# Expert layer of a perceiver block: rows by indirect DMA, biases by TensorE, weights of the highest expert asked for ahead

### Which function is being tuned?

```python
def _L0_ffn_ref(x, gate_w, gate_b, w1, b1, w2, b2):   # x: 512 tokens x 512, 8 experts, hidden 2048
    logits = jnp.einsum('bsd,de->bse', x, gate_w) + gate_b
    scores = jax.nn.softmax(logits, axis=-1)
    topk_s, topk_i = jax.lax.top_k(scores, 2)
    dispatch = jnp.einsum('bske,bsk->bse', jax.nn.one_hot(topk_i, 8), topk_s)
    xf, wf = x.reshape(-1, 512), dispatch.reshape(-1, 8)
    out = jnp.zeros_like(xf)
    for i in range(8):
        wi = wf[:, i:i + 1]
        h = jax.nn.relu(xf * wi @ w1[i] + b1[i])
        y = h @ w2[i] + b2[i]
        out = jnp.where(wi > 0, y, out)      # the higher of a token's two experts stays
    return out.reshape(x.shape)
...
x = x + _L0_xattn_ref(_layernorm(x), ctx_768, ...)    # 8192 context rows, 16 heads
x = x + _L0_attn_ref(_layernorm(x), ...)              # causal, 16 heads
x = x + _L0_ffn_ref(_layernorm(x), ...)               # the stage that the change is in
```

### What does the change do?

The routing block asks for the first half of expert 7's weights before anything else and for the second half after the normalised rows; x and the normalised rows are stored to DRAM. Tiles are numbered from the highest expert down, and expert 7 always has one. Routing now makes, by one more matmul, three small tables by tile and place: the row to read, the row to write, the weight. In the loop, GpSimd gathers rows of both DRAM copies by indirect DMA, ScalarE multiplies the gathered rows by their weight, and GpSimd writes the finished rows to the output by indirect DMA. The biases are split in high and low halves in an earlier block, and a matmul of a 0/1 matrix with the two halves opens each accumulation. ScalarE's ReLU writes the high half of the hidden rows directly from PSUM. Both weight matrices come as one array in the layout of the chunks.

```diff
@@ test_and_output
+                for b, name, n in zip(braw, ("b1", "b2"), wide_b):
+                    sp.dma_start(b[:, :], d[name].rearrange("e (q c) -> (e q) c", c=n)).then_inc(bias_in, 16)
+                sp.wait_ge(bias_low, 2)
+                for half, part in enumerate((bh, bl)):
+                    for b, b_d, n in zip(part, (s.b1_d, s.b2_d), wide_b):
+                        sp.dma_start(b_d[half].rearrange("e (q c) -> (e q) c", c=n), b[:, :].bitcast(F32))\
+                          .then_inc(s.bias_out, 16)
+                sp.wait_ge(s.bias_out, 64)
@@ feed_forward, routing block
+        def high(act, n, i, wait_free=True):
+            act.wait_ge(w_in[i], n * 16 + 16)
...
+            act.copy(wh[i % HC][:, :, :], raw[i][:, :, :]).then_inc(wh_done, 1)
+        def low(eng, n, i, done=None):
+            eng.wait_ge(wh_done, n * WC + i + 1)
+            eng.tensor_tensor(wl[i % HC][:, :, :], raw[i][:, :, :], wh[i % HC][:, :, :].bitcast(F32),
+                              ALU.subtract).then_inc(done or wl_dve, 1)
...
                 def _(sp):
+                    for i in range(HC):
+                        sp.dma_start(raw[i][:, :, :], d["w12"][E - 1, i, :, :, :]).then_inc(w_in[i], 16)
                     sp.dma_start(gw[:, :, :], d["gate_w"].rearrange("(k p) e -> p k e", p=P)).then_inc(loaded, 16)
...
+                    sp.dma_start(x_d.rearrange("(t p) c -> p t c", p=P), x[:, :, :]).then_inc(rows_out, 16)
                     sp.dma_start(iota8[:, :], d["iota"][0:E].partition_broadcast(P)).then_inc(loaded, 16)
                     sp.dma_start(iotaT[:, :], d["iota"][0:TILES].partition_broadcast(P)).then_inc(loaded, 16)
-                    sp.wait_ge(table_done, 1)
-                    e = sp.value_load(table[0:1, 0:1], min_val=0, max_val=E - 1)
-                    for i in range(WC):
-                        sp.dma_start(raw[i][:, :, :], chunk(e, i)).then_inc(w_in[i], 16)
+                    sp.wait_ge(s.ln.xn_done, 3 * NT)
+                    sp.dma_start(xn_d.rearrange("(t p) c -> p t c", p=P), xn[:, :, :]).then_inc(rows_out, 16)
+                    for i in range(HC, WC):
+                        sp.dma_start(raw[i][:, :, :], d["w12"][E - 1, i, :, :, :]).then_inc(w_in[i], 16)
+                    sp.wait_ge(rows_out, 32)
@@ tensor
-                    pe.wait_ge(loaded, 112)
+                    pe.wait_ge(loaded, 128)
...
+                    for t in range(NT):
+                        pe.wait_ge(put_done, t + 1)
+                        last = pe.matmul(ps[:, 1536:1536 + 2 * TILES], put[:, t, :],
+                                         what[:, t, :, :].rearrange("p a b -> p (a b)"),
+                                         start=(t == 0), stop=(t == NT - 1))
+                    last.then_inc(slots_made, 1)
@@ vector, in place of the scaling and splitting of xn
                     s.ln.vector_keep(dve, 2, xnT)
+                    for i in range(2):
+                        low(dve, 0, i)
                     dve.wait_ge(lg_made, 1)
...
+                    for t in range(NT):
+                        dve.tensor_scalar(put[:, t, :], iota[:, :], place[:, t:t + 1], None, ALU.is_equal)\
+                           .then_inc(put_done, 1)
+                    low(dve, 0, 2)
+                    dve.wait_ge(slots_made, 1)
+                    number = ps[:, 1536:1536 + TILES]
+                    dve.tensor_scalar(read_at[:, :], number, -1.0, 0.0, ALU.add, ALU.max).then_inc(slots_done, 1)
...
@@ expert block
-            POOL_LOW = (1, HC - 1, WC - 1)
+            POOL_LOW = (HC - 1, WC - 1)
@@ gpsimd
                     with pool.Fori(0, tiles(pool)) as it:
-                        low(it, WC - 1)
-                        b1_src, b2_src = biases(bass.ds(it + 1, 1))
-                        pool.wait_ge(hf_kept, it * HC + HC)
-                        pool.dma_start(b1[:, :], b1_src).then_inc(b1_in, 16)
-                        low(it + 1, 1)
-                        low(it + 1, HC - 1)
-                        pool.wait_ge(y_done, it + 1)
-                        pool.dma_start(b2[:, :], b2_src).then_inc(b2_in, 16)
+                        pool.tensor_copy(read_now[:, 1:2], read_at[:, bass.ds(it, 1)]).then_inc(place_now, 1)
+                        pool.tensor_copy(write_now[:, :], write_at[:, bass.ds(it, 1)]).then_inc(place_now, 1)
+                        pool.wait_ge(scaled, it + 2)
+                        pool.tensor_copy(read_now[:, 0:1], read_at[:, bass.ds(it + 1, 1)]).then_inc(place_now, 1)
+                        pool.tensor_copy(weight_now[:, :], weight[:, bass.ds(it + 1, 1)]).then_inc(place_now, 1)
+                        pool.wait_ge(place_now, it * 4 + 6)
+                        step()
+                        pool.indirect_dma_start(res[:, :], **at(x_d, 1)).then_inc(before_in, 16)
+                        pool.indirect_dma_start(xr[:, :], **at(xn_d, 0)).then_inc(rows_in, 16)
+                        low(pool, it, WC - 1, wl_pool)
+                        following = biases(bass.ds(it + 1, 1))
+                        pool.wait_ge(w2_used, it * HC + HC + 1)
+                        pool.wait_ge(bias_out, 64)
+                        load_biases(*following)
+                        pool.wait_ge(slots_done, 3)
+                        pool.wait_ge(y_done, it + 2)
+                        pool.indirect_dma_start(out, bass.IndirectOffsetOnAxis(ap=write_now[:, 0:1], axis=0), y[:, :],
+                                                None, bounds_check=T - 1, oob_is_err=False).then_inc(out_done, 16)
+                        low(pool, it + 1, HC - 1, wl_pool)
+                        pool.wait_ge(out_done, it * 16 + 16)
@@ tensor
                     def first_product(it, i):
+                        if i == 0:
+                            pe.wait_ge(b_in, it * 32 + 32)
+                        pe.matmul(bank(ps, i % 2), pick[:, :], brow[:, i * 512:i * 512 + 512], start=True, stop=False)
                         split_ready(it, i)
...
-                            if i == HC - 2:
-                                gather(it + 1)
...
-                        for t in range(NT):
-                            for i, part in enumerate((yh, yl)):
-                                last = pe.matmul(bank(ps, sc_bank[t]), permT[:, t, :], part[:, :],
-                                                 start=(i == 0), stop=(i == 1))
-                            last.then_inc(sc_made, 1)
@@ vector
-                            dve.tensor_copy(hT[0][:, part, :], hf[i % 2][:, :, :]).then_inc(hh_kept, 1)
...
-                            dve.tensor_tensor(hT[1][:, part, :], hf[i % 2][:, :, :], hT[0][:, part, :].bitcast(F32),
-                                              ALU.subtract).then_inc(hl_kept, 1)
+                            dve.scalar_tensor_tensor(hT[1][:, part, :], turned, 0.0, hT[0][:, part, :].bitcast(F32),
+                                                     ALU.max, ALU.subtract).then_inc(hl_kept, 1)
...
-                            dve.tensor_tensor(x[:, t, :], x[:, t, :], bank(ps, sc_bank[t]), ALU.add)\
-                               .then_inc(sc_added, 1)
-                        low(it + 1, 2)
+                        dve.wait_ge(before_in, it * 16 + 16)
+                        dve.wait_ge(place_now, it * 4 + 3)
+                        dve.tensor_tensor(y[:, :], bank(ps, 4), res[:, :], ALU.add).then_inc(y_done, 1)
+                        low(dve, it + 1, 2)
@@ scalar
+                    def scale(it):
+                        act.wait_ge(rows_in, it * 16 + 16)
+                        act.activation(xs[:, :], xr[:, :], ACT.Copy, scale=weight_now[:, 0:1]).then_inc(scaled, 1)
...
+                            act.activation(hT[0][:, 4 * i:4 * i + 4, :].rearrange("p q n -> p (q n)"),
+                                           bank(ps, 2 + i % 2), ACT.Relu).then_inc(hh_kept, 1)
@@ layer
-        feed_forward(s, d, x1, x1)
-                sp.dma_start(out.rearrange("(t p) c -> p t c", p=P), x1[:, :, :]).then_inc(done, 16)
+        feed_forward(s, d, x1, out)
```

More of the change, by code:

```diff
@@ L21 @@
 EPS = 1e-5
+E, HID = 8, 2048
 KB = 512
@@ L792, in test_and_output @@
         wo_in, xb_in = sem("wo_in"), sem("xb_in")
+        wide_b = (E * HID // P, E * C // P)
+        braw = [sb(f"bias_{i}", [P, n]) for i, n in enumerate(wide_b)]
+        bh = [sb(f"bias_h{i}", [P, n], F32R) for i, n in enumerate(wide_b)]
+        bl = [sb(f"bias_l{i}", [P, n], F32R) for i, n in enumerate(wide_b)]
+        bias_in, bias_high, bias_low = sem("bias_in"), sem("bias_high"), sem("bias_low")
         den_made, rec_done, div_done, o_ready, low_done, mid_done, min_done, sum_made, y_made, out_sum = \
@@ L866, in _ @@
                        .then_inc(o_ready, 1)
+                act.wait_ge(bias_in, 32)
+                for i in range(2):
+                    act.copy(bh[i][:, :], braw[i][:, :]).then_inc(bias_high, 1)
 def cross_output(s, d, oacc, x_out):
@@ L1296, in rb @@
```

(118 more changed lines are left out.)

170 lines of the change are left out of this document (67 added, 103 removed).

### What did one profiled run look like?

The page is one execution under the profiler, slowest core; times in us unless marked ns, Lnnn a source line. Parts: engine busy times, 40 slices in busy tenths (PEclk is TensorE's granted clock), DMA queues, the critical chain, the costliest instruction groups (busy, mean ns, idle before and its releaser), DMA issues. The chain is left out here.

```text
span 1330.8 us, 17811 instructions
## 1 busy us (share of the span) xinstructions
PE 1174.5 (88%) x6018; PEld 734.2 (55%) x6018; DVE 1109.1 (83%) x1027; ACT 852.2 (64%) x1126; POOL 308.2 (23%) x153
## 2 busy tenths in 40 slices
PE   5699999999999999999999997486772698888885
PEld 3455555555555555555555542275532576666664
DVE  4488988898988898988889888946955789999997
ACT  3277777777777777777777775215721666666663
POOL 2010010010010011001001001425710534444444
PEclk9899999999999999999999999787886899999999
DMA  7844344434434334434433331448002967767671
GB/s 223 207 102 119 79 104 119 99 97 108 115 95 112 101 87 118 116 77 107 118 96 95 87 95 39 168 80 174 1 0 89 353 244 264 261 246 262 245 244 47
DMA packets 96198, 179.35 MB, mean 135 GB/s; under 512 B 12112, under 2 KB 12640, under 8 KB 96160
## 3 DMA queue, kind: packets, MB, share of 16 engines
q1 hardware_dynamic: 94192, 173.29, 45.3%
q0 software_dynamic: 1968, 5.58, 1.8%
HBM read 97.04 MB, written 2.10 MB: 74 GB/s over the span
## 5 line engine op out<-in xcount | busy, mean ns | idle before, releaser
L519 DVE TENSOR_TENSOR den_acc<-den_acc,probs 128x2048 f32<-128x2048 f32 x192 | 456.1, 2376 | 94.5 <-ACT probs L398 87.8
L398 ACT ACTIVATE probs<-psum 128x1024 f32<-128x1024 f32 x384 | 382.5, 1027 | 189.4 <-PE psum L300 177.8
L300 PE MATMUL psum<-wide,k_stack 128*128 128x512 f32 x1024 | 337.3, 412 | 17.8 <-DMA wide<-qh 10.7
L300 PEld LDWEIGHTS psum<-wide,k_stack 128*128 128x128 f32 x1024 | 172.5, 189 | 177.1 <-issue 105.6
L169 POOL TENSOR_TENSOR ctx_l<-ctx_raw,ctx_h 128x512 fp32r<-128x512 f32 x48 | 80.7, 1684 | 628.6 <-ACT ctx_h L402 628.6
L337 PE MATMUL psum<-probs,v 128*32 128x512 f32 x1536 | 191.1, 600 | 0.0
L1722 ACT CAST wsplit_h<-w 128x2048 fp32r<-128x2048 f32 x68 | 129.2, 1917 | 58.1 <-PE psum L1571 58.0
L1524 POOL TENSOR_TENSOR wsplit_l<-w,wsplit_h 128x2048 fp32r<-128x2048 f32 x26 | 133.2, 5124 | 140.2 <-ACT wsplit_h L1722 140.1
L519 DVE TENSOR_TENSOR den_acc<-den_acc,x 128x2048 f32<-128x2048 f32 x64 | 153.0, 2390 | 0.1
L398 ACT ACTIVATE x<-psum 128x1024 f32<-128x1024 f32 x128 | 126.5, 1025 | 0.0
L1647 DVE TENSOR_TENSOR wsplit_l<-w,wsplit_h 128x2048 fp32r<-128x2048 f32 x42 | 102.6, 2443 | 0.5 <-ACT wsplit_h L1722 0.4
(11 more groups left out here) (215 smaller groups left out, 1713.5 us busy)
## 6 DMA issues: line engine op xcount, KB each, us to landing
w<-in_w SPq DMA_DIRECT2D x68, 1024.0 KB, 7.1
k_stack<-k_split SPq DMA_DIRECT2D x512, 128.0 KB, 2.7
ctx_raw<-in_ctxT SPq DMA_DIRECT2D x16, 768.0 KB, 4.6
b<-in_b POOLq DMA_DIRECT2D x9, 256.0 KB, 3.4
wide<-qh SPq DMA_DIRECT2D x8, 256.0 KB, 7.0
q_stack_s<-qh_s SPq DMA_DIRECT2D x8, 256.0 KB, 5.3
q_stack_s<-ql_s SPq DMA_DIRECT2D x8, 256.0 KB, 5.7
k_stack_s<-khl_s POOLq DMA_DIRECT2D x8, 256.0 KB, 11.1
```

The lines of the kernel that those rows point to most:

```text
L300: last = pe.matmul(sbank(j), ks[:, g, j, c * P:c * P + P], qs[:, j, g, :], start=True, stop=True)
L398: act.activation(pr[i % RING][:, 2 * pair:2 * pair + 2, :], ps[:, pair * 1024:pair * 1024 + 1024], ACT.Exp).then_inc((ea_done, eb_done)[pa ...
L519: dve.tensor_tensor(dacc[:, g, :, :], dacc[:, g, :, :], pr[i % RING][:, :, :], ALU.add).then_inc(den_added, 1)
```

### What were the times without the change?

| | us |
|---|---|
| measured, median of 3 (lowest, highest) | 1342.46 (1340.37, 1344.44) |
| the profiled execution, its own time | 1332.43 |
| its span in the trace | 1330.8 |
| busy in the whole span: TensorE / VectorE / ScalarE / GpSimd | 1174.5 / 1109.1 / 852.2 / 308.2 |
| routing block begins (its first loads are issued) | 998.71 |
| the small loads of routing have landed, gate matmuls begin | 1005.64 |
| table ready, SyncE issues eight weight loads | 1022.61, for 12.45 |
| the expert block's first instruction on ScalarE | 1035.48 |
| in 1184 to 1219, about one tile: TensorE / VectorE / ScalarE / GpSimd busy | 30.46 / 32.88 / 22.52 / 18.22 of 35.00 |

### Faster or slower?

Change in run time: -3.7%.

The changed kernel took 1290.79 us (median of four runs, 1285.57 to 1295.25) against 1341.41 before (four runs, 1333.45 to 1344.44); the ratio is 0.963, 95% interval 0.9575 to 0.9686. The profiled execution took 1295.25 us, its span is 1293.6.

The account below looks back on a forecast made before the run. The prediction put TensorE at about 27 us per tile and GpSimd's chain at 27 to 31, and took a period of 29 us. Sum: 1342.5 - 38 (tiles) - 6 (end) + 2 (start) = 1300 us, range 1282 to 1320.

Parts of the forecast that it names:

- TensorE's 26.6 us of waits for the low half of hT go: Expert stage: TensorE's waits for VectorE's cast of hT, 26.6 us over the eight tiles, go with that cast.
- Freed of waits, TensorE sets the pace at 27 us: Expert stage: TensorE is left with about 22.2 + 1.2 + 3.5 = 27 us per tile: matmuls, bias matmuls, transposes.
- the transposes, 3.5 us: TensorE, each tile: transposes were taken as some 3.5 us of the 27 us left per tile.
- The additions to x and the placement go; no price was put on them: Expert stage: the change takes the placement and the additions to x away; no time was given for them.
- GpSimd's chain of 27 to 31 us, from one tile's y to the next tile's biases, makes the period 29: GpSimd's queue between tiles: chain estimated at 27 to 31 us, period taken as 29 us, 38 us less over eight tiles.
- the forecast for the stage, 42 us less: Whole changed stage: 38 us less from the tiles, 6 us less at the end, 2 us more at the start.
- At the end 6 us less: After the last y: one scatter in place of the final store should save about 6 us.
- At the start 2 us more: Before the first product: weights already there save about 8 us, small loads queued behind weights cost 10; net 2 later.
- The delay of the small loads, 10 us: Start of routing: the gate's small loads queue behind 4 MB of weights, 10 us.

### Why was the prediction right, and where its steps missed?

The forecast was 1300 us, 1282 to 1320; 1290.79 was measured. The main cause of the gain is that VectorE's split of the hidden rows no longer stands still under GpSimd's weight subtractions on TensorE's path. With that part alone made in the kernel before (ScalarE writes the high half from PSUM, VectorE reads PSUM for the low half; the bias b1 is left out) it took 1308.8 us against 1338.6, 29.8 of the 50.6 us; with that part alone undone in the changed kernel it took 1325.4 us, some 33 us more. The Trainium skill, SBUF — State Buffer, section "Who interferes with whom", says that a VectorE instruction with two SBUF inputs, or one in a two-port mode, which a cast can enter, is fully blocked when a GpSimd instruction that reads SBUF came first, and that one with at most one SBUF input outside those modes isn't. The traces agree: a cast took 0.42 us alone and 4.87 under GpSimd, a subtraction with two SBUF operands 0.69 and 5.58, one with an operand in PSUM 0.69 under GpSimd as well.

- *TensorE's 26.6 us of waits for the low half of hT go.* Right in place, a little low in size: 29.8 us in time, 3.9 us per tile.
- *Freed of waits, TensorE sets the pace at 27 us.* The period came to 27.8, but that this is near 27 is luck. With sixteen matmuls added per tile TensorE waited for nothing, and the period was 29.3 us; less their 3.7 us, its own work is 25.6 us per tile. The term that was too large is the transposes, 3.5 us, which stood in no row; in that run twenty of them took 1.8 us per tile. The other 2 us of the period are waits at the border between tiles, so those sixteen matmuls cost 14.5 us in all and not 30. At that border two chains end together: the split of the next tile's rows, which stands behind two weight subtractions on VectorE, of which one is held (6.30 us for two), and GpSimd's bias loads.
- *The additions to x and the placement go; no price was put on them.* That was a missing term. Four additions put back behind y cost 20.4 us; by the trace they push VectorE's next weight subtraction under GpSimd's, and TensorE waits 18.0 us for it. The prices of matmuls and additions meet at the same border and can't be added up; how the last 20 us split between them stays open.
- *GpSimd's chain of 27 to 31 us, from one tile's y to the next tile's biases, makes the period 29.* The chain is there, but a little shorter: 26.5 to 28.0 us over the first six tiles. Its three indirect transfers took 2.7, 2.1 and 2.2 us. GpSimd idled 6.3 us per tile until y was there, but its biases landed only at the end of that time, within 0.6 us of the first matmul that needs them, and at two of seven borders they were the last thing that TensorE waited for. No run made this chain alone shorter. The period of 27.8 is 8 x 1.2 = 10 us better than forecast; the two ends below took 9 us of that back, so that the forecast for the stage, 42 us less, came near the 43.7 of the traces by misses that cancel.
- *At the end 6 us less.* 3.1: after the scatter GpSimd splits 1 MB of weights (4.52 us) for a tile that doesn't come, and the kernel ends 8.4 us after that split begins. No run left it out.
- *At the start 2 us more.* 8.1 in the traces. The delay of the small loads, 10 us, was sized well: the gate's matmuls began 17.2 us into routing, 6.9 before. Two things were missed. These matmuls took 7.00 us in place of 4.63: TensorE had waited 11.3 us before them and ran them at a granted clock of 0.50 (1.2 GHz) throughout, where before it had waited 1.1 us and the clock was 0.78 on average. And from the table to the first product only 4.0 us were saved, not 8, as the first gathered rows came 7.5 us after their issue. With the small loads ahead of the weights the first product came 48.7 us into routing, not 53.9.

Neither the layout of the weights in one array nor the early weights alone was tried; before the change ScalarE's casts of the weights waited for TensorE, not for transfers (58.0 of 58.1 us).

### What carries over to other kernels?

Where GpSimd and VectorE work side by side, look for an instruction whose longest time is ten times its shortest (here 4.87 and 0.42 us), and see what GpSimd does then: an operand in PSUM takes it off that meeting. Work moved to ScalarE leaves it too, but the next instruction with both operands in SBUF can be held instead. A VectorE instruction put into a free gap can still cost its full time if it pushes the next one under GpSimd's. An engine that idles behind a load that it has issued need not have room: count from the landing (GpSimd's 6.3 us of idle time left 0.6 at the most). Requests made early belong behind the small loads that the next decision waits for.

### What was not expected of the hardware?

GpSimd's indirect transfers are stretched as well. The scatter took 2.20 us on average in the changed kernel, where it is issued during VectorE's subtraction of weights with both operands in SBUF, and 1.06 us when four additions, one operand in PSUM, were put back on VectorE in that place. GpSimd's copies of one column took 0.17 us at the least, and the longest, 2.26 us, ran beside such a subtraction. The section of the Trainium skill named above reports a `tensor_tensor` that didn't stall a transfer issued by GpSimd; for these indirect ones the measurement decides.
